# Turning the mixing stage's operands with DMA transfers in place of TensorE transposes, in a decoder layer

## The chip, the cores and the metric

One core of one Trainium2 chip runs the whole layer in one launch. The metric is the device time of one execution in microseconds (us). Every time below is from the profile and the trace of one profiled execution, or from the timed runs where it says so.

## The reference, cut to what matters

The layer takes 2048 tokens (32 sequences of 64) of 512 features and adds three blocks to x. The change touches the first; the other two are cross attention with 32 heads, and a gated feed-forward block on 4-bit weights.

```python
def _L0_attn_ref(x):                       # called as x = x + attn(layernorm(x))
    f = jnp.fft.rfft(xh, axis=-1)          # along the 512 features of a row
    corr = jnp.fft.irfft(f * jnp.conj(f), n=L, axis=-1)
    top_k = int(FACTOR * math.log(L))      # 6
    weights, delay = jax.lax.top_k(corr, top_k)
    tmp_corr = jax.nn.softmax(weights, axis=-1)
    idx = (init_index + delay[..., None]) % L
    pattern = jnp.take_along_axis(xh, idx, axis=-1)
    return jnp.sum(pattern * tmp_corr[..., None], axis=-2)
x = x + _L0_attn_ref(_layernorm(x))
x = x + _L0_xattn_ref(_layernorm(x), ctx_4096, ...)
x = x + _L0_ffn_ref(_layernorm(x), ...)
```

## The kernel before

The kernel has three stages, `mixing_phase`, `attention_phase` and `ffn_phase`, one after the other. Everything is done in pairs of float16 halves, `hi` and `lo`, of which three products are summed (`split_mm`, L94), so that each operand is split after it is made: `hi` is a copy rounded to float16, `lo` what is left.

**Mixing.** The 2048 rows are cut into 8 pieces of 256 rows (two tiles of 128). They belong in turn to two streams, 0 and 1, four pieces each. The Fourier transforms are matrix products with tables (`fwd`, `inv`). For these the operand must lie with the features on the partitions, so it is turned first. A piece goes through these steps:

- *first:* VectorE takes the row statistics and the reciprocal root (L503 to L514), ScalarE normalises (L393) and makes `xs1` hi (L425), POOL makes `lo` (L294; VectorE at L538 for the very first piece). TensorE turns the rows: 16 transposes of 128x128 (`turn`, L313) into the PSUM tile `low`. ScalarE (L470) and VectorE (L625) copy them into `rowsT`.
- *front:* TensorE transforms (48 products, L94 into `high`). ScalarE copies and squares (L407, L409), VectorE adds (L544), ScalarE and VectorE split the power spectrum (`pw`, L419 and L555). TensorE makes the correlations (L353 into `low`); ScalarE copies them out (L431); VectorE finds the top six (L575, L579); ScalarE takes exponentials (L452); VectorE keeps six of them (L590); the softmax weights are split into `xs2` (L456 hi, L601 lo). TensorE turns these too (16 transposes), and ScalarE (L467) and VectorE (L620) copy them into the same `rowsT`.
- *back*, one half-turn later: TensorE transforms the weights; VectorE multiplies with the rows' spectrum (L550 to L564), ScalarE and VectorE split the result (`ys`, L437, L523), TensorE transforms back (the inverse, 24 products, L94 into `low`), and VectorE adds to x (L596).
- *late*, another half-turn later: the new x is normalised for the attention stage (L393, L416, L288), turned by TensorE (16 transposes, into the other stream's `low`), and copied by ScalarE (`out_T`, L385) into `xT`. Seven pieces go this way; the last is turned in the attention stage.

**Order.** `half_turns` writes the order out by hand: ten half-turns, 0 to 9, and each engine has its own function `half` that issues its part of up to four pieces:

```python
half(2 * c + 3, (0, c + 1), (1, c), (0, c), (1, c + 1))   # front, back, late, first
half(2 * c + 4, (1, c + 1), (0, c + 1), (1, c), (0, c + 2))
```

Half-turns 3 to 7 have all four parts; 0 has only *first*, 1 and 2 lack some, 8 has no *first*, 9 has only *back* and *late*. Every engine works through its list in order; semaphores tie the lists together. ScalarE's `half` runs: spectra, late rows (normalise, hi), `pw`, first rows (normalise, hi), `ys`, correlations out, exponentials, weights hi, the copy of ctx (L465), copies out. VectorE's: layer norms of both pieces in one chain, power, products, `pw` lo, mixing, top six, weights lo, the additions, copies out. POOL scales ctx (L282), makes the `lo` parts, and splits ctx (L298).

**SP** issues the loads. At the start, in this order: the first 256 rows of x, `fwd`, the next 256 rows, `inv`, the other 1536 rows (L246 to L250), and ctx for both streams (L252); then one ctx piece per half-turn (L256), after the `lo` part of the one before; at the end of the stage the first weights of the attention stage.

**Attention** turns its probabilities by DMA already (`turn_probs`, L747, on SP): each step makes two transposes of 128x512 float16, `hi` and `lo`.

Of the kernel before, what the change touches and what calls it, by code (L numbers as in the profile page):

```python
# [17 lines left out]
F16 = mybir.dt.float16  # L18
# [99 lines left out]
def mixing_phase(g):  # L118
# [16 lines left out]
    with ExitStack() as ctx:  # L135
# [14 lines left out]
        def stream(u):  # L150
# [4 lines left out]
            else:  # L155
# [25 lines left out]
            st.low16 = st.low[:, :, :].bitcast(F16).rearrange("p a (k n) -> p a k n", k=KT)  # L181

            st.ln1, st.ln1_hi, st.ln1_lo, st.t1, st.t1_hi, st.t1_lo, st.dft = (
                sem(f"m{u}_{x}") for x in ("ln1", "ln1_hi", "ln1_lo", "t1", "t1_hi", "t1_lo", "dft"))
# [9 lines left out]
            st.tw, st.tw_hi, st.tw_lo, st.dftw = (sem(f"m{u}_{x}") for x in ("tw", "tw_hi", "tw_lo", "dftw"))  # L194
# [4 lines left out]
            st.ln2, st.ln2_hi, st.ln2_lo, st.t2, st.t2_out = (  # L199
                sem(f"m{u}_{x}") for x in ("ln2", "ln2_hi", "ln2_lo", "t2", "t2_out"))  # L200
# [42 lines left out]
        def _(sp):  # L243
# [5 lines left out]
            sp.dma_start(inv[:, :, :, :], d["inv"]).then_inc(s_inv, 16)  # L249
            sp.dma_start(x1[:, 2 * QT:, :], xv[:, 2 * QT:, :]).then_inc(s_x, 16)  # L250
            for u, st in enumerate(streams):
                sp.dma_start(st.raw[:, :, :], cv[:, :, tokens(u, 0)]).then_inc(st.landed, 16)  # L252
            for c in range(NQ - 1):
                for u, st in enumerate(streams):
                    sp.wait_ge(st.c_lo, c + 1)
                    sp.dma_start(st.raw[:, :, :], cv[:, :, tokens(u, c + 1)]).then_inc(st.landed, 16)  # L256
# [9 lines left out]
        def _(pool):  # L266
# [9 lines left out]
            def half(n, front, back, late, first):  # L276
# [13 lines left out]
                if first and not is_turn(n, 0):  # L290
                    w, cn = first
                    sn = streams[w]
                    pool.wait_ge(sn.ln1_hi, cn + 1)
                    pool.tensor_tensor(sn.xs1[:, 1, :, :], sn.xn[:, :, :], sn.xs1[:, 0, :, :],  # L294
# [9 lines left out]
        def _(pe):  # L304
            def turn(low16, xs, split, at, done, passes=(0, 1)):


                for a in passes:
                    for t in range(QT):
                        if t == 0 or at[t] is not at[t - 1]:  # L310
                            pe.wait_ge(split[a], at[t])
                        for k in range(KT):
                            mm = pe.transpose(low16[:, a, k, t * P:(t + 1) * P],  # L313
                                              xs[:, a, t, k * P:(k + 1) * P], g.ident[:, :])
                    mm.then_inc(done, 1)

# [7 lines left out]
            def half(n, front, back, late, first):  # L324
                if back:
                    w, cb = back
                    sw = streams[w]
                    pe.wait_ge(sw.tw_hi, cb + 1)
                    pe.wait_ge(sw.tw_lo, cb + 1)
# [1318 lines left out]
```

## Time and profile before

| | |
|---|---|
| timed runs, median of 3 | 2006.18 us (2004.49 to 2006.76) |
| profiled execution | 2011.41 us |
| its span, first to last instruction | 2009.4 us |
| its mean granted TensorE clock | 0.99 |
| busy share: TensorE, VectorE, ScalarE, POOL | 96%, 67%, 37%, 18% |
| mixing stage | 0 to 226 us |
| loads of 512 KB of Wq for the attention stage, issue to landing | 4.0 us (median of 16) |

How to read it: PE is TensorE's products, PEld its weight loads, DVE VectorE, ACT ScalarE, POOL GpSimd, SPq the queue of SyncE. L followed by a number is a line of the kernel. In a timeline, a row gives the start and the length in us, the engine, the line, the operation, what it writes and from what, the shapes, how many instructions are merged (x), and in brackets how long the engine had idled before and what released it. A length is that of the instructions from their start to their end; the next may start a little before that end, as they are pipelined. PEclk is the clock that TensorE was granted, 1.00 for 2.4 GHz and 0.50 for 1.2 GHz. The mixing stage is a tenth of the time.

### The profile page before, as it was taken

The numbers are of one execution on the slowest core, as the hardware profiler recorded it, in microseconds if no ns is written. First come the engines' busy times: TensorE is split into PE (matmuls) and PEld (weight loads), VectorE is DVE, ScalarE is ACT, GpSimd is POOL, SyncE is SP. The second block draws the span as 40 slices with busy tenths as digits, with TensorE's granted clock in tenths as the row PEclk, the third lists the DMA queues.
The fourth block names the chain that finished last, engine by engine and source line by source line (L and its number), as shares of the span: only waits on it lengthen the run. The fifth ranks groups of instructions, "written<-read, shape, count | busy, mean of one in ns | idle before, by whom it ended". The sixth has DMA issues, their size and how long they took to land. (4 is left out here: it accounts for less than half of the span.)

```text
span 2009.4 us, 38694 instructions
## 1 busy us (share of the span) xinstructions
PE 1934.5 (96%) x16624; PEld 1096.8 (55%) x16624; DVE 1352.8 (67%) x2466; ACT 743.9 (37%) x1195; POOL 355.8 (18%) x253
## 2 busy tenths in 40 slices
PE   5899799999999999999999999999999998899998
PEld 4666455565555655556555565555655555334443
DVE  4888656666666666666666666765666658787776
ACT  4677323233232323333232323232332323455554
POOL 2333200000000001000010000010000001465665
PEclk8999899999999999999999999999999999999999
DMA  4000221321212121322212121212212110100000
GB/s 157 22 22 12 71 69 28 89 64 48 77 44 73 39 73 43 87 65 55 72 45 78 39 72 42 75 37 59 64 26 66 27 22 12 58 1 22 22 11 32
DMA packets 190475, 101.52 MB, mean 51 GB/s; under 512 B 144736, under 2 KB 176224, under 8 KB 190048
## 3 DMA queue, kind: packets, MB, share of 16 engines
q1 hardware_dynamic: 190304, 99.05, 18.1%
q8 instruction: 131, 2.15, 0.4%
q14 instruction: 40, 0.33, 0.1%
HBM read 75.16 MB, written 7.08 MB: 41 GB/s over the span
## 5 line engine op out<-in xcount | busy, mean ns | idle before, releaser
L94 PE MATMUL out_ps<-wo_split,headsT 128*128 128x512 f16 x1536 | 350.7, 380 | 1.0 <-DVE x L1072 1.0
L94 PE MATMUL proj_ps<-cT,wk_split 128*128 128x512 f16 x1536 | 343.7, 380 | 4.7 <-DVE qT L1024 4.7
L94 PE MATMUL proj_ps<-xT,wq_split 128*128 128x512 f16 x1536 | 343.3, 380 | 4.2 <-DVE wq_split L1016 3.7
L94 PE MATMUL proj_ps<-wv_split,cT 128*128 128x256 f16 x3072 | 346.5, 273 | 0.0
L94 PEld LDWEIGHTS proj_ps<-wv_split,cT 128*128 128x128 f16 x3072 | 295.4, 98 | 36.6
L809 POOL TENSOR_TENSOR bias<-bias,mask 128x512 f32<-128x512 f32 x64 | 84.5, 1321 | 1044.0 <-DMA bias<-in_fside_Bx32xSxS 1044.0
L94 PEld LDWEIGHTS proj_ps<-cT,wk_split 128*128 128x128 f16 x1536 | 150.5, 98 | 187.9 <-issue 5.3
L94 PEld LDWEIGHTS proj_ps<-xT,wq_split 128*128 128x128 f16 x1536 | 150.5, 98 | 186.4 <-DVE wq_split L1016 4.2
L94 PEld LDWEIGHTS out_ps<-wo_split,headsT 128*128 128x128 f16 x1536 | 139.7, 98 | 183.1 <-DVE x L1072 43.3
L1024 DVE SCALAR_TENSOR_TENSOR kT<-proj_ps,kT 128x512 f16<-128x512 f32 x128 | 88.5, 692 | 195.8 <-ACT kT L938 195.8
L1520 DVE SCALAR_TENSOR_TENSOR part<-group_ps,gu_scale,part 128x512 f32<-128x512 f32 x220 | 160.4, 747 | 65.5 <-PE group_ps L1417 30.4
L1024 DVE SCALAR_TENSOR_TENSOR v<-proj_ps,v 128x512 f16<-128x512 f32 x128 | 88.5, 692 | 166.7 <-ACT v L938 166.7
L1417 PE MATMUL group_ps<-xT,gu_int 128*128 128x512 f16 x704 | 182.8, 381 | 9.6 <-DVE part L1520 5.1
L1024 DVE SCALAR_TENSOR_TENSOR qT<-proj_ps,qT 128x512 f16<-128x512 f32 x128 | 88.3, 691 | 123.2 <-ACT qT L938 123.0
L1072 DVE SCALAR_TENSOR_TENSOR x<-out_ps,x 128x512 f32<-128x512 f32 x256 | 169.4, 683 | 0.0
L938 ACT ACTIVATE kT<-proj_ps 128x512 f16<-128x512 f32 x128 | 76.4, 597 | 243.1 <-PE proj_ps L94 243.1
L938 ACT ACTIVATE v<-proj_ps 128x512 f16<-128x512 f32 x128 | 76.4, 597 | 224.8 <-PE proj_ps L94 224.8
L1432 PE MATMUL down_ps<-wd_split,inner 128*128 128x512 f16 x528 | 143.7, 384 | 4.3 <-POOL inner L1569 2.5
L938 ACT ACTIVATE qT<-proj_ps 128x512 f16<-128x512 f32 x128 | 76.3, 597 | 168.6 <-PE proj_ps L94 168.3
L1417 PEld LDWEIGHTS group_ps<-xT,gu_int 128*128 128x128 f16 x704 | 66.5, 98 | 100.3 <-DVE part L1520 16.9
L944 ACT ACTIVATE exps<-scores 128x512 f32<-128x512 f32 x64 | 40.4, 631 | 207.5 <-DVE scores L1041 207.5
L949 ACT ACTIVATE probs<-exps 128x512 f16<-128x512 f32 x64 | 40.3, 630 | 162.0 <-DVE exps L1054 162.0
(151 smaller groups left out, 2174.6 us busy)
## 6 DMA issues: line engine op xcount, KB each, us to landing
bias<-in_fside_Bx32xSxS SPq DMA_DIRECT2D x64, 256.0 KB, 3.0
room<-in_L_xattn_Wq SPq DMA_DIRECT2D x16, 512.0 KB, 4.0
room<-in_L_xattn_Wk SPq DMA_DIRECT2D x16, 512.0 KB, 5.0
room<-in_L_xattn_Wv SPq DMA_DIRECT2D x16, 512.0 KB, 6.0
room<-in_L_xattn_Wo SPq DMA_DIRECT2D x16, 512.0 KB, 6.7
gu_raw<-in_gu_q SPq DMA_DIRECT2D x11, 512.0 KB, 4.4
out<-x SPq DMA_DIRECT2D x16, 256.0 KB, 2.0
x<-in_x SPq DMA_DIRECT2D x1, 3072.0 KB, 17.2
```

Of the source, the lines that this page charges most:

```text
L94: mm = eng.matmul(out, lhs(a, k), rhs(b, k), start=(first and n == 0 and m == 0), stop=(last and n == end and m == len(PASSES) - 1))
L809: pool.tensor_tensor(rows, rows, mask[:, c * NG:(c + 1) * NG, :], ALU.add).then_inc(s_biasmask, 1)
L938: act.activation(proj_target(w, c, h, 0), proj_ps[:, h, :], ACT.Copy, scale=proj_scale(w)).then_inc(s_proj_hi, 1)
L944: act.activation(e[:, :, :], s[:, :, :], ACT.Exp).then_inc(s_exp, 1)
L949: act.activation(ps[:, c % 2, 0, :, :], e[:, :, :], ACT.Copy).then_inc(s_prob_hi, 1)
L1024: dve.scalar_tensor_tensor(proj_target(w, c, h, 1), proj_ps[:, h, :], proj_scale(w), proj_target(w, c, h, 0), ALU.mult, ALU.subtract).then ...
L1072: dve.scalar_tensor_tensor(rows, out_ps[:, t % 2, :], 2.0 ** -(SH_V + SH_W), rows, ALU.mult, ALU.add).then_inc(s_added, 1)
L1417: mm = pe.matmul(group_ps[:, at % BANKS, :], g.gu_int[:, j, b, :], xT[:, a, b % KT, c * CH:(c + 1) * CH], start=(a == 0), stop=(a == 1))
L1432: mm = pe.matmul(down_ps[:, t, :], inner[:, n % RING, a, t * P:(t + 1) * P], wd[:, j, b, :], start=(j == 0 and m == 0), stop=(j == NT - 1 ...
L1520: dve.scalar_tensor_tensor(held(n, b), group_tile(b), scale(n, b), held(n, b), ALU.mult, ALU.add).then_inc(s_dve_out, 1)
```

## The change

In the mixing stage no operand is turned by TensorE any more. SP issues DMA transposes of 128x512 float16 straight from `xs1` or `xs2` into `rowsT` or `xT`, four for each turn (two tiles, hi and lo), each counted on a semaphore. SP has a `half` of its own with the order ctx load, late rows, first rows, weights. The copies out of PSUM (L385, L467, L470, L620, L625) are gone. TensorE waits for the landings instead, and in the attention stage's first projections for those of `xT`. The waits that used to come through the copies (`low` being free, `xs1` and `xn` being read) are written out. Left out of the diff: the declarations of semaphores (`rows_in`, `weights_in` and `xT_in` are pairs, one each for hi and lo) and of `low16`, the float16 view of `low`. `inv` and the 1536 rows of x are issued by ScalarE after the first rows have landed.

```diff
@@ -246,14 +246,46 @@
             sp.dma_start(x1[:, QT:2 * QT, :], xv[:, QT:2 * QT, :]).then_inc(s_x1, 16)
-            sp.dma_start(inv[:, :, :, :], d["inv"]).then_inc(s_inv, 16)
-            sp.dma_start(x1[:, 2 * QT:, :], xv[:, 2 * QT:, :]).then_inc(s_x, 16)
 ...
                 sp.dma_start(st.raw[:, :, :], cv[:, :, tokens(u, 0)]).then_inc(st.landed, 16)
-            for c in range(NQ - 1):
-                for u, st in enumerate(streams):
-                    sp.wait_ge(st.c_lo, c + 1)
-                    sp.dma_start(st.raw[:, :, :], cv[:, :, tokens(u, c + 1)]).then_inc(st.landed, 16)
+            def turn(dst, xs, a, t, landed):
+                sp.dma_start_transpose(dst, xs[:, a, t, :]).then_inc(landed, 16)
+            def half(n, front, back, late, first):
+                if back:
+                    w, cb = back
+                    sw = streams[w]
+                    if cb < NQ - 1:
+                        sp.wait_ge(sw.c_lo, cb + 1)
+                        sp.dma_start(sw.raw[:, :, :], cv[:, :, tokens(w, cb + 1)]).then_inc(sw.landed, 16)
+                if late:
+                    v, cl = late
+                    sl = streams[v]
+                    for a in range(2):
+                        sp.wait_ge((sl.ln2_hi, sl.ln2_lo)[a], cl + 1)
+                        for t in range(QT):
+                            at = (first_tile(v, cl) + t) * P
+                            turn(g.xT[:, a, :, at:at + P], sl.xs1, a, t, sl.xT_in[a])
+                if first:
+                    x, cn = first
+                    sn = streams[x]
+                    if back:
+                        sp.wait_ge(sn.dftw, BK * (cb + 1))
+                    for a in range(2):
+                        sp.wait_ge((sn.ln1_hi, sn.ln1_lo)[a], cn + 1)
+                        for t in range(QT):
+                            turn(sn.rowsT[:, a, :, t * P:(t + 1) * P], sn.xs1, a, t, sn.rows_in[a])
+                if front:
+                    u, cf = front
+                    st = streams[u]
+                    sp.wait_ge(st.dft, BK * (cf + 1))
+                    for t in range(QT):
+                        for a in range(2):
+                            sp.wait_ge((st.w_hi, st.w_lo)[a], QT * cf + t + 1)
+                            turn(st.rowsT[:, a, :, t * P:(t + 1) * P], st.xs2, a, t, st.weights_in[a])
+            half_turns(sp, half)
@@ -291,6 +323,8 @@
                     pool.wait_ge(sn.ln1_hi, cn + 1)
+                    if cn > 1:
+                        pool.wait_ge(sn.xT_in[1], 16 * QT * (cn - 1))
@@ -302,18 +336,6 @@
         def _(pe):
-            def turn(low16, xs, split, at, done, passes=(0, 1)):
 ...
-                    mm.then_inc(done, 1)
@@ -322,30 +344,27 @@
             def half(n, front, back, late, first):
-                if back:
-                    w, cb = back
-                    sw = streams[w]
-                    pe.wait_ge(sw.tw_hi, cb + 1)
-                    pe.wait_ge(sw.tw_lo, cb + 1)
 ...
                     st = streams[u]
-                    pe.wait_ge(st.t1_hi, cf + 1)
-                    pe.wait_ge(st.t1_lo, cf + 1)
+                    for a in range(2):
+                        pe.wait_ge(st.rows_in[a], 16 * QT * (cf + 1))
 ...
                 if back:
+                    w, cb = back
+                    sw = streams[w]
+                    for a in range(2):
+                        pe.wait_ge(sw.weights_in[a], 16 * QT * (cb + 1))
                     transform(sw, sw.dftw)
-                if late:
-                    v, cl = late
-                    sl = streams[v]
-                    turn(other(v).low16, sl.xs1, (sl.ln2_hi, sl.ln2_lo), [cl + 1] * QT, sl.t2, passes=(0,))
 ...
                     pe.wait_ge(st.pw_lo, cf + 1)
+                    if cf > 0:
+                        pe.wait_ge(st.added, QT * cf)
@@ -353,12 +372,9 @@
                         mm.then_inc(st.correlated, 1)
-                if late:
-                    turn(other(v).low16, sl.xs1, (sl.ln2_hi, sl.ln2_lo), [cl + 1] * QT, sl.t2, passes=(1,))
 ...
                     for t in range(QT):
-                        if late:
-                            pe.wait_ge(sl.t2_out, 2 * cl + t + 1)
+                        pe.wait_ge(sw.corr_out, QT * cb + t + 1)
@@ -366,24 +382,12 @@
                         mm.then_inc(sw.inverse, 1)
-                if front:
-                    turn(st.low16, st.xs2, (st.w_hi, st.w_lo), [QT * cf + t + 1 for t in range(QT)], st.tw)
-                if first:
-                    v, cn = first
-                    sn = streams[v]
-                    if back:
-                        pe.wait_ge(sn.added, QT * cb + QT)
-                    turn(sn.low16, sn.xs1, (sn.ln1_hi, sn.ln1_lo), [cn + 1] * QT, sn.t1)
 ...
         def _(act):
-            def out_T(dst, low16, u, c, a, done, out):
-                act.wait_ge(done, 2 * c + a + 1)
-                act.activation(dst[:, a, :, tokens(u, c)], low16[:, a, :, :], ACT.Copy).then_inc(out, 1)
@@ -422,9 +426,9 @@
                     act.wait_ge(sn.ln1, cn + 1)
+                    if cn > 1:
+                        act.wait_ge(sn.xT_in[0], 16 * QT * (cn - 1))
                     act.activation(sn.xs1[:, 0, :, :], sn.xn[:, :, :], ACT.Copy).then_inc(sn.ln1_hi, 1)
-                if late:
-                    out_T(g.xT, other(v).low16, v, cl, 0, sl.t2, sl.t2_out)
@@ -442,11 +446,11 @@
                     correlations_out(0)
-                if late:
-                    out_T(g.xT, other(v).low16, v, cl, 1, sl.t2, sl.t2_out)
 ...
                         correlations_out(t)
+                    if late:
+                        act.wait_ge(sl.ln2_lo, cl + 1)
@@ -463,12 +467,11 @@
                     act.activation(g.cT[:, 0, :, tokens(u, cf)], st.raw[:, :, :], ACT.Copy).then_inc(st.c_hi, 1)
-                    act.wait_ge(st.tw, 2 * cf + 1)
-                    act.activation(st.rowsT[:, 0, :, :], st.low16[:, 0, :, :], ACT.Copy).then_inc(st.tw_hi, 1)
-                if first:
-                    act.wait_ge(sn.t1, 2 * cn + 1)
-                    act.activation(sn.rowsT[:, 0, :, :], sn.low16[:, 0, :, :], ACT.Copy).then_inc(sn.t1_hi, 1)
+            act.wait_ge(s_x0, 16)
+            act.dma_start(inv[:, :, :, :], d["inv"]).then_inc(s_inv, 16)
+            xv = d["x"].rearrange("b s d -> (b s) d").rearrange("(t p) d -> p t d", p=P)
+            act.dma_start(x1[:, 2 * QT:, :], xv[:, 2 * QT:, :]).then_inc(s_x, 16)
@@ -616,13 +619,6 @@
                     dve.reciprocal(st.rden[:, :], st.den[:, :]).then_inc(st.inverted, 1)
-                    dve.wait_ge(st.tw, 2 * cf + 2)
-                    dve.tensor_copy(st.rowsT[:, 1, :, :], st.low16[:, 1, :, :]).then_inc(st.tw_lo, 1)
-                if first:
-                    v, cn = first
-                    sn = streams[v]
-                    dve.wait_ge(sn.t1, 2 * cn + 2)
-                    dve.tensor_copy(sn.rowsT[:, 1, :, :], sn.low16[:, 1, :, :]).then_inc(sn.t1_lo, 1)
@@ -826,6 +822,10 @@
                     pe.wait_ge(s_wlo[w], i + 1)
+                if w == 0 and i == 0:
+                    for u in range(2):
+                        for a in range(2):
+                            pe.wait_ge(g.s_xT[u][a], 32 * min(c + 1, NCH - u))
```

## Rows read from the trace of the kernel before

**Rows 1.** Windows: one half-turn, then its end: length, busy time (x instructions), PEclk, DMA.

```profile
113.08:137.00 23.92, 21.77 (x181) 15.63 (x182) 19.97 (x50) 17.70 (x29) 9.15 (x5) 1.00 0.07 23
132.50:137.00 4.50, 2.56 (x35) 1.82 (x33) 4.00 (x8) 4.18 (x9) 2.06 (x1) 1.00 0.00 0
```

**Rows 2.** Timeline of TensorE in that half-turn (start, length, instructions, idle time before).

```profile
113.08 10.64 PE L94 MATMUL high<-rowsT,room 128*128 128x256 f16 x96 [0.88 <-DVE rowsT L625]
...
124.00 2.75 PE L353 MATMUL low<-room,ys 128*128 128x512 f16 x12
...
127.41 5.34 PE L94 MATMUL low<-room,ys 128*128 128x512 f16 x24 [0.21 <-DVE ys L523]
...
137.00 10.64 PE L94 MATMUL high<-rowsT,room 128*128 128x256 f16 x96 [0.90 <-DVE rowsT L625]
```

**Rows 3.** Timeline of VectorE, from L559 to just before the next L559.

```profile
123.75 0.69 DVE L559 TENSOR_TENSOR corr<-spec,high 128x512 f32<-128x512 f32 x1 [0.43 <-PE high L94]
...
134.89 0.15 DVE L618 RECIPROCAL rden<-den 128x2 f32<-128x2 f32 x1
...
136.74 2.46 DVE L503 BATCH_NORM_STATS2 mix_stats<-x 128x6 f32<-128x512 f32 x4
...
142.35 0.16 DVE L514 SCALAR_TENSOR_TENSOR mix_offset<-mix_mean_var,mix_rstd 128x4 f32<-128x4 f32 x1
143.55 0.70 DVE L544 TENSOR_TENSOR high<-sq,high 128x512 f32<-128x512 f32 x1 [1.04 <-ACT high L409]
...
146.55 0.69 DVE L555 SCALAR_TENSOR_TENSOR ys<-high,ys 128x512 f16<-128x512 f32 x1
```

**Rows 4.** Tile probsT, attention stage: SP's transposes, ns min/median/max, and time to landing.

```profile
L747 SPq DMA_TRANSPOSE probsT<-probs x128: 1191/1252/1467, 257.9 to 1696.6; - x128
...
DMA to landing us min/median/max: 2.4/2.5/4.1
```

**Rows 5.** Timeline of SP: one pair of these transposes.

```profile
301.58 2.50 SPq L747 DMA_TRANSPOSE probsT<-probs  x2
```

**Rows 6.** Timeline of ScalarE in the same half-turn.

```profile
131.56 0.61 ACT L456 ACTIVATE gu_int<-marked 128x512 f16<-128x512 f32 x1
...
143.44 1.50 ACT L393 ACTIVATE xn<-x,mix_offset,mix_rstd 128x512 f32<-128x512 f32 x2
...
145.94 0.58 ACT L419 ACTIVATE ys<-high 128x512 f16<-128x512 f32 x1
```

**Rows 7.** Timeline of SP at the start: issues of the bulk of x and of ctx.

```profile
2.72 0.75 SPq L250 DMA_DIRECT2D x<-in_x  x1
3.51 6.25 SPq L252 DMA_DIRECT2D gu_raw<-in_ctx_T  x1
```

**Rows 8.** Timeline of ScalarE in half-turns 0 and 1.

```profile
8.99 1.52 ACT L393 ACTIVATE xn<-x,mix_offset,mix_rstd 128x512 f32<-128x512 f32 x2 [6.99 <-DVE mix_offset L514]
...
33.48 0.61 ACT L456 ACTIVATE gu_int<-marked 128x512 f16<-128x512 f32 x1
```

**Rows 9.** Timeline of TensorE: the transforms of half-turns 1 and 2.

```profile
14.78 7.87 PE L94 MATMUL high<-rowsT,room 128*128 128x256 f16 x48 [0.83 <-issue]
...
39.13 12.88 PE L94 MATMUL high<-rowsT,room 128*128 128x256 f16 x96 [0.88 <-DVE rowsT L625]
```

**Rows 10.** Windows: the stretch of the first loads; the last columns are PEclk, DMA, GB/s.

```profile
2.00:22.00 20.00, 9.27 (x60) 7.00 (x61) 9.47 (x38) 4.68 (x6) 0.43 (x1) 1.00 0.99 365
```

**Rows 11.** Timeline of POOL: the second half of stream 1's first rows.

```profile
27.70 2.12 POOL L294 TENSOR_TENSOR xs<-xn,xs 128x1024 f16<-128x1024 f32 x1 [3.35 <-ACT xs L425]
```

**Rows 12.** Windows: the beginning of the transform of half-turn 9.

```profile
208.00:210.00 2.00, 2.00 (x11) 1.40 (x10) 1.65 (x9) 0.00 (x0) 0.78 (x1) 0.50 0.03 8
```

**Rows 13.** Timeline of TensorE in half-turn 9: transform and inverse.

```profile
207.54 7.08 PE L94 MATMUL high<-rowsT,room 128*128 128x256 f16 x48 [1.06 <-ACT rowsT L467]
...
218.31 6.78 PE L94 MATMUL low<-room,ys 128*128 128x512 f16 x24 [1.07 <-DVE ys L523]
```

**Rows 14.** Timeline of VectorE: the last addition of the mixing stage.

```profile
225.12 0.75 DVE L596 SCALAR_TENSOR_TENSOR x<-low,rden,x 128x512 f32<-128x512 f32 x1 [1.75 <-PE low L94]
```

More of the change, by code:

```diff
@@ L180, in stream @@
             st.y = (st.imag, st.real)
-            st.low16 = st.low[:, :, :].bitcast(F16).rearrange("p a (k n) -> p a k n", k=KT)
-            st.ln1, st.ln1_hi, st.ln1_lo, st.t1, st.t1_hi, st.t1_lo, st.dft = (
-                sem(f"m{u}_{x}") for x in ("ln1", "ln1_hi", "ln1_lo", "t1", "t1_hi", "t1_lo", "dft"))
+            st.ln1, st.ln1_hi, st.ln1_lo, st.dft = (sem(f"m{u}_{x}") for x in ("ln1", "ln1_hi", "ln1_lo", "dft"))
+            st.rows_in = [sem(f"m{u}_rows_in{a}") for a in range(2)]
+            st.weights_in = [sem(f"m{u}_weights_in{a}") for a in range(2)]
             st.squared, st.powered, st.pw_hi, st.pw_lo = (
@@ L192, in stream @@
             st.inverted = sem(f"m{u}_inverted")
-            st.tw, st.tw_hi, st.tw_lo, st.dftw = (sem(f"m{u}_{x}") for x in ("tw", "tw_hi", "tw_lo", "dftw"))
+            st.dftw = sem(f"m{u}_dftw")
             st.parts, st.mixed, st.y_hi, st.y_lo = (sem(f"m{u}_{x}") for x in ("parts", "mixed", "y_hi", "y_lo"))
             st.inverse, st.added = sem(f"m{u}_inverse"), sem(f"m{u}_added")
-            st.ln2, st.ln2_hi, st.ln2_lo, st.t2, st.t2_out = (
-                sem(f"m{u}_{x}") for x in ("ln2", "ln2_hi", "ln2_lo", "t2", "t2_out"))
+            st.ln2, st.ln2_hi, st.ln2_lo = (sem(f"m{u}_{x}") for x in ("ln2", "ln2_hi", "ln2_lo"))
+            st.xT_in = g.s_xT[u]
             st.landed, st.scaled, st.c_hi, st.c_lo = (
@@ L304, in _ @@
         def _(pe):
-            def turn(low16, xs, split, at, done, passes=(0, 1)):
[L308 to L314, printed above, removed]
-                    mm.then_inc(done, 1)
             def transform(st, done):
@@ L1609, in build @@
         g.room = ctx.enter_context(nc.sbuf_tensor("room", [P, 4096], F32))
+        g.s_xT = [[ctx.enter_context(nc.semaphore(f"s_xT{u}_{a}")) for a in range(2)] for u in range(2)]
         g.s_pT = ctx.enter_context(nc.semaphore("s_pT"))
```

## The prediction

> **What bounds the kernel now.** TensorE is busy for 96% of the span, but that is an average over three stages, so I went to the stage that the change edits, the first 226 us. The table of windows shows one half-turn of it: 23.92 us, TensorE 21.77 busy, VectorE 19.97, ScalarE 17.70, clock 1.00; in its last 4.5 us TensorE does only the transposes and is busy 2.56 [rows 1]. So there TensorE is not the limit, it waits. The timeline of TensorE repeats exactly: two transforms from 113.08, the correlation from 124.00, the inverse from 127.41, then turns, and the next transforms from 137.00 after a wait for VectorE's copy L625 [rows 2]. What ends last is a circle: transform, mixing, inverse, weights, turn in TensorE, copy out by VectorE, transform.
>
> I measure everything from L, the start of L559 (VectorE's first step after the second transform has ended); here L = 123.75 [rows 3]. It repeats every 23.9 us, from 52.0 (end of half-turn 2's transforms) to 195.4 (123.75 + 3 × 23.9): six periods.
>
> **The steady part.** Removed: 368 TensorE transposes (128 rows, 128 weights, 112 late rows), 30 copies on ScalarE, 16 on VectorE. Added: 92 DMA transposes on SP, at most 12 in a half-turn. What a transpose costs: 128 of the same 128x512 f16 shape already stand in the attention stage, 1.19 to 1.47 us of SP each (median 1.25), and 2.4 to 4.1 (median 2.5) to land [rows 4]; two in a row take 2.50 [rows 5]. I take i = 1.25 and 2.5, as both fill their rows but for single outliers. Four circles then replace the old one:
>
> 1. VectorE and ScalarE. VectorE's last step of the half now ends the chain at L + 11.2 (L618, 134.89 + 0.07 to the next), since L620 and L625, which fill most of the 1.85 us to L503, are gone. Statistics and roots, L503 to the end of L514, take 142.51 - 136.74 = 5.77, to L + 17.0 [rows 3]. ScalarE normalises the late rows, splits them and only then writes pw: 143.44 to L555 at 146.55 is 3.1; with 0.1 of hand-over and 0.64 of L555, the next L is at 17.1 + 3.1 + 0.64 = L + 20.85 [rows 3, 6]. L544 doesn't delay it: it comes 6.55 after the transforms begin (143.55 - 137.00), and those begin at L + 10.1 (circle 3) [rows 2, 3].
> 2. Weights. The first are ready at L + 8.42 (131.56 + 0.61) [rows 6]; four issues of 1.25 put the last at 8.5 + 3.75, landed at L + 14.75. The second transform starts then, and L follows its start by 5.43 (123.75 - 113.08 - 5.24, half of the pair's 10.47 pitch): L + 20.2 [rows 2, 3].
> 3. Rows. The late rows' first half is split 2.6 after the normalising begins, L + 19.75. SP issues four late and four first transposes, the last at + 7 × 1.25, landed at L + 31.0; POOL's second halves, 2.1 each, come before their turn. Two transforms later, 5.24 + 5.43, is the L after next: 41.7, or 20.85 a half-turn.
> 4. SP itself. All twelve, weights last, land at 19.75 + 12i + 1.25, and L follows 5.43 later: 26.4 + 12i for two half-turns, so 13.2 + 6i = 20.7 each.
>
> So T = 20.9, a gain of 3.0 in each of six: **-18.0**. With i = 1.47, the dearest row, circle 4 gives 22.0; that is the upper end (-11.4); circle 1 holds the lower end at 20.85.
>
> The other edits here. The wait for `added` ahead of the correlation and that for `corr_out` ahead of the inverse concern work of the half-turn before. ScalarE's new wait ahead of the exponentials (behind it stand the weights, and all that waits for them) is for POOL's late split, done at L + 1.0 (19.75 + 2.1 - 20.85); the exponentials come behind inverse inputs, correlations and maxima, after the inverse has begun at L + 3.66. The two waits for late rows landed concern the half-turn before. The ctx load on SP stands behind the last weights at L + 13.5, as its own wait ends near there. All nothing, covered by 15 us until the next use. The first correlations gain nothing: VectorE orders them.
>
> **The start.** Bulk of x and inv move to ScalarE, after the first rows have landed. One such issue takes 0.75 on SP, and 6.25 where the queue was full [rows 7]. ScalarE starts its first work at 8.99 after 6.99 idle [rows 8]; between the landing and that lie VectorE's statistics and roots, 5.77 for four tiles [rows 3] and over 4 for these two, so two short issues are covered; if that cover goes, up to 2.5 us are late. The first transforms start at 14.78 now [rows 9]. The DMA engines are 0.99 busy from 2 to 22 us at 365 GB/s [rows 10], and SP's own queue holds 3 MB ahead of the first transposes. Without any conflict these go out from 8.99 + 2.6 = 11.6 and the last lands at 11.65 + 3.75 + 2.5 = 17.9; behind everything, 22 + 1.4 (their own 0.5 MB) + 1 = 24.5. Saturation speaks for neither end; I take 21.5, 6.7 late. Then half-turn 1 has only one stream, and there the change frees a wait: the first weights come 19.3 after the first transform (33.48 + 0.61 - 14.78) [rows 8, 9], the last land 25.6 after it, while stream 1's rows, split by 29.82 [rows 11], 15.0 after it, land at 19.1, so that its transform (12.88 for two here, 6.44 each [rows 9]) runs ahead of them. L comes 25.6 + 6.44 + 0.2 = 32.2 after the first transform, where it was 39.13 + 12.88 - 14.78 = 37.2: 5.0 back. Together **+1.7** (ends -1.9 and +4.7).
>
> **The end.** Half-turn 9 has no front, so nothing hides the turn. Its transform started at 207.54, L + 12.1; now its weights land at L + 14.75, and TensorE idles from the inverse's end at L + 9.0. Clock: already with transposes in that gap it fell to 0.50 [rows 12] and the transform took 7.08 instead of 5.24 [rows 2, 13]. I take 7.6 (7.08 to 10.5, all of it at half clock). Then 3.65 to the inverse, 6.8 to the last addition and 0.75 for it [rows 13, 14]: 14.75 + 7.8 + 3.65 + 6.8 + 0.75 = 33.8 after L, where it was 225.87 - 195.45 = 30.4: **+3.4** (ends +2.9 and +6.3). The weight loads behind the last late rows on SP go out some 10 us before the stage ends and land in 4; the attention stage's waits for them and for x turned cost nothing.
>
> **Sum:** -18.0 + 1.7 + 3.4 = -12.9. The profiled execution took 2011.4, so 1998.5; it stands 5.2 above the median of the runs, 2006.2, and from that the forecast is **1993.3**.
>
> **A rule against it.** A DMA transpose of 128x512 takes 1.25 us of its queue, 0.31 for each 128x128 [rows 4]. The Trainium skill (VectorE: DVE Perf Modes, The three transpose paths) lists 1309 ns for a 128x128 by DMA against 390 on TensorE, and advises TensorE where PSUM will do. By that figure, as an estimate, i would be 5.2 and the sum some 129 us slower, 2135. By the rows it is four times too dear for this shape.
>
> **The rivals.** *Slower: SP becomes the bound.* No row shows more than two transposes in a row; in runs of twelve each might wait for the one ahead of it. T = 13.2 + 6i; with 5 us lost at the ends, the change loses from T = 23.1, i = 1.65. At i = 2.0 T is 25.2: 6 × 1.3 + 5.1 = +12.9, 2019; at 2.5, each waiting for the landing of the last, +31, 2037. Against it: 128 issues, none above 1.47, and pairs with no gap. 0.13, of which 0.01 for the rule above. *Somewhat dearer transposes,* i = 1.47: -11.4 + 5.1, 2000: 0.08. *No change: the clock falls in every half-turn,* as TensorE then has two bare gaps of about 1 us around the inverse. That costs the transform 1.8 [rows 2, 13], T = 22.7, -7.2 + 5.1, 2004. Against it: 132.5 to 137.0 is 43% idle and keeps clock 1.00 [rows 1]. 0.09. *It doesn't do what it says,* SP's fixed order (late, first, weights) holding a ready transpose back: this is in circles 3 and 4, already at their limit, and is the first rival's mechanism at a smaller i.
>
> **How the numbers follow.** Forecast 0.70, its own range 1989 to 1999 (start and end at their ends). The range takes in the dearer transposes, 1988 to 2003, leaving out the slower rival and part of the clock's. This kernel's runs tell 0.2% apart: below 2002.2 faster (0.70 + 0.08), above 2010.2 slower (0.13), the rest between.
>
> **What would show it.** L559 every 20.9 us; SP's transposes at 1.25 and 2.5, also eight in a row; the first transform at 21.5; the last half-turn's transform 14.8 after L; the stage over near 213 instead of 226, and all behind it as before. The forecast is wrong if issues lengthen in runs, if TensorE's clock is under 1.00 between half-turns 3 and 8, or if the first rows land past 24.5.

## The result

The kernel with the change takes **2003.78 us** (median of 20 executions, 2000.28 to 2006.38), the kernel before 2006.18 (20 executions, 2002.77 to 2008.87). The ratio is 0.9984 with a 95% interval of 0.9978 to 0.9990, a gain of 2.0 to 4.4 us, in the main under the 0.2% at which the chances were divided. The forecast was 1993.3 with a range to 2003: the median lies 0.8 above its upper end.

The profiled execution took 2006.07 with a span of 2004.3, where it was 2011.41 and 2009.4. The mixing stage ends at 221.87, not 225.87: 4.0 of the forecast 12.9 are there. Behind it 1782.4 us are left, where there were 1783.5. That rest is the same code in every kernel below and scatters from 1778 to 1784, so the kernels are compared by their mixing stage, each from its one profiled execution, cut into the prediction's three pieces:

| us | first transform | L of half-turn 2 | six periods, mean | last L to end | stage end |
|---|---|---|---|---|---|
| before | 14.78 | 52.05 | 23.90 | 30.4 | 225.87 |
| forecast | 21.5 | 53.7 | 20.9 | 33.8 | 213 |
| after | 25.15 | 57.76 | 21.72 | 33.8 | 221.87 |

The miss of 8.9 is thus 4.1 in the start, 6 × 0.82 = 4.9 in the steady part, and nothing in the end.

### The steady part

Timeline of VectorE, kernel after: L559 has become L562. The first and the last L of the six periods, and the last addition.

```profile
57.76 0.69 DVE L562 TENSOR_TENSOR corr<-spec,high 128x512 f32<-128x512 f32 x1 [0.61 <-PE high L94]
...
188.06 0.69 DVE L562 TENSOR_TENSOR corr<-spec,high 128x512 f32<-128x512 f32 x1 [0.61 <-PE high L94]
...
221.12 0.75 DVE L599 SCALAR_TENSOR_TENSOR x<-low,rden,x 128x512 f32<-128x512 f32 x1 [1.75 <-PE low L94]
```

Before, the six periods were 23.89 to 23.92 (one L stands in [rows 3]). Now the six periods are 21.24, 22.51, 21.30, 21.68, 22.09 and 21.49, mean (188.06 - 57.76) / 6 = 21.72. Periods of one fixed order that lie 1.3 us apart are a reason to look for something that the order doesn't contain.

Windows, kernel after: the six periods, the loads at the start, and a stretch of the last half-turn's transform (columns as in [rows 1], then DMA share and GB/s).

```profile
57.76:188.06 130.30, 112.27 (x793) 76.15 (x792) 111.17 (x278) 82.60 (x147) 54.45 (x24) 1.00 0.47 91
4.00:24.00 20.00, 0.00 (x0) 0.00 (x0) 9.55 (x37) 3.86 (x4) 2.77 (x1) 1.00 1.04 352
204.00:206.00 2.00, 2.00 (x11) 1.40 (x10) 0.00 (x0) 1.97 (x3) 0.00 (x0) 0.50 0.04 8
```

The granted clock is 1.00 over all six periods: the rival in which it falls there didn't come. TensorE is busy 112.27 of 130.30, less of the time than in [rows 1]: it waits more, and for transfers.

Timelines of SP, then of TensorE, kernel after.

```profile
66.25 5.94 SPq L253 DMA_TRANSPOSE rowsT<-gu_int  x4
...
77.58 5.14 SPq L253 DMA_TRANSPOSE xT<-xs  x4
82.81 5.16 SPq L253 DMA_TRANSPOSE rowsT<-xs  x4
88.07 5.81 SPq L253 DMA_TRANSPOSE rowsT<-gu_int  x4
```

```profile
25.15 7.58 PE L94 MATMUL high<-rowsT,room 128*128 128x256 f16 x48 [25.15 <-DMA rowsT<-xs]
...
73.57 5.40 PE L94 MATMUL high<-rowsT,room 128*128 128x256 f16 x48 [1.58 <-DMA rowsT<-gu_int]
...
96.08 5.40 PE L94 MATMUL high<-rowsT,room 128*128 128x256 f16 x48 [1.35 <-DMA rowsT<-gu_int]
...
203.13 7.34 PE L94 MATMUL high<-rowsT,room 128*128 128x256 f16 x48 [6.08 <-DMA rowsT<-gu_int]
...
214.17 6.91 PE L94 MATMUL low<-room,ys 128*128 128x512 f16 x24 [3.69 <-DVE ys L526]
```

The weights' first transpose goes out at 66.25, L + 8.49, as forecast (L + 8.42 and a hand-over). But the four take 5.94 of SP and not 5.0, and their transform starts at 73.57, L + 15.81 where circle 2 had L + 14.75. The four of the first rows at 82.81 take 5.16. One of the weights' four is long: at 67.48 it holds SP for 2.09. The same stands in all seven half-turns that turn weights up to the last L, always among the weights, 1.93 to 2.31 us long. At each of them lies a transfer of 16 KB that is not the kernel's own.

In the half-turn after the first all twelve transposes stand in one row on SP, late rows, first rows, weights (77.58 to 93.88). The weights go out only behind the first rows, at L + 9.06 (L = 79.01), and their transform starts at 96.08, L + 17.07.

DMA view, kernel after, from 66.00 to 72.40: 40 slices of 0.16 us, digits as in the profile's second part, and the queues.

```profile
DMA  0000000008999500069993000000003999400029
GB/s 0 0 0 0 0 0 0 0 11 171 226 210 222 130 3 0 0 141 226 216 182 16 16 11 11 0 1 0 0 0 75 216 218 219 88 3 0 0 40 214
...
q8 instruction: 1, 0.02, 1.0%
q14 instruction: 1, 0.01, 0.3%
```

Each burst of five slices is one transpose. Between the first and the second lie three empty slices, 0.5 us; between the second and the third eight, 1.3 us. One packet of 16 KB is on a queue of instructions, q8, for 1.02 us from 68.12 on (the view puts a packet down at its start). Such a piece comes once in a half-turn (47.62, 68.12, 90.38, 111.98, 134.02, 156.12, 177.63), each beside the long transpose. That these pieces are TensorE's instructions is shown by experiments 2 and 9. The 8 KB pieces of the other queue, q14, are not the cause of the long ones: those at 111.23, 134.39, 156.13 and 177.85 have none within 3 us. But one at 94.49 stands beside a transpose of the weights, issued at 92.61, that lands after 3.33.

What a piece does to the transposes is plainest at 90.38. DMA view, kernel after, from 90.30 to 92.90 (slices of 0.065 us):

```profile
DMA  0900379999998999971000010101001000157999
GB/s 0 252 0 0 67 161 213 193 224 189 213 213 185 154 64 16 0 0 8 8 8 8 8 12 8 12 8 12 8 16 12 0 0 0 28 87 146 221 181 252
```

The piece (252 at its start) lasts until 91.50. Of the transpose issued at 89.33, 480 of 512 packets of 256 bytes start by 91.32; the other 32, a sixteenth, come one behind the other from 91.49 to 92.29, and only then the next transpose's packets begin. So this transpose lands after 3.77 and not 2.5, and the issue of the next holds SP for 1.93. At 134.02, 156.12 and 177.63 it is the same: 33 or 34 packets start when the piece ends.

### The start

Transposes on SP (L253), kernel after, from 0 to 20 us: ns min/median/max of the issues, and their landing.

```profile
L253 SPq DMA_TRANSPOSE rowsT<-xs x4: 1327/1662/4012, 11.6 to 18.6; - x4
...
DMA to landing us min/median/max: 6.3/10.1/11.1
```

DMA view, kernel after, from 0 to 24 us: share in 40 slices, bytes of each queue (q10 is ScalarE's), the bulk of x with its size and time to landing.

```profile
DMA  0008999999999988999999999999999999999999
...
q1 hardware_dynamic: 3636, 3.61, 48.2%
q10 hardware_dynamic: 1696, 4.19, 47.9%
...
x<-in_x ACTq DMA_DIRECT2D x1, 3072.0 KB, 19.0
```

The first transposes go out at 11.59, just as worked out (11.6), from a queue of SP that has no bulk ahead of them. They land between 21.9 and 24.9, 6.3 to 11.1 later, as the DMA engines are full to the end of the window: the bulk of x, issued at 4.79 on ScalarE's queue, lands at 23.8. The first transform starts at 25.15, beyond the bound of 24.5.

### The profile page after: what moved, and what is told of

The parts are those of the page before. It is cut to its first block and busy times, and to the rows that moved or that the text cites. A ratio compares the mean times of both kernels' runs of the same rounds, so it can differ in the third digit from the quotient of the medians.

```text
span 2004.3 us, 38034 instructions
## 1 busy us (share of the span) xinstructions
PE 1907.0 (95%) x16256; PEld 1072.8 (54%) x16256; DVE 1341.7 (67%) x2450; ACT 716.9 (36%) x1165; POOL 355.3 (18%) x253
## 3 DMA queue, kind: packets, MB, share of 16 engines
HBM read 75.16 MB, written 7.08 MB: 41 GB/s over the span
## 5 line engine op out<-in xcount | busy, mean ns | idle before, releaser
L94 PE MATMUL high<-rowsT,room 128*128 128x256 f16 x768 | 93.2, 285 | 46.4 <-DMA rowsT<-xs 33.8
```

The source lines that it names most:

```text
L94: mm = eng.matmul(out, lhs(a, k), rhs(b, k), start=(first and n == 0 and m == 0), stop=(last and n == end and m == len(PASSES) - 1))
```

## The experiments

**1. The bulk of x held back** until the first rows have landed: its issue stands in ScalarE's `half`, behind `xs1` hi. All else is as in the change.

```diff
+                if is_turn(n, 0):
+                    for a in range(2):
+                        act.wait_ge(streams[0].rows_in[a], 16 * QT)
+                    xv = d["x"].rearrange("b s d -> (b s) d").rearrange("(t p) d -> p t d", p=P)
+                    act.dma_start(x1[:, 2 * QT:, :], xv[:, 2 * QT:, :]).then_inc(s_x, 16)
...
             act.wait_ge(s_x0, 16)
             act.dma_start(inv[:, :, :, :], d["inv"]).then_inc(s_inv, 16)
-            xv = d["x"].rearrange("b s d -> (b s) d").rearrange("(t p) d -> p t d", p=P)
-            act.dma_start(x1[:, 2 * QT:, :], xv[:, 2 * QT:, :]).then_inc(s_x, 16)
```

> The changed kernel, but ScalarE issues the 1536 rows of x only after the first four transposes have landed. In the changed kernel these were issued from 11.6 us on and landed at 21.9 to 24.9, the last three after the bulk of x at 23.8. Theory A, the first transposes wait behind the loads of both queues: the remaining 4 MB of loads are in by about 13, the transposes land near 18, the first transform starts at 18.5 instead of 25.15 and everything behind it comes 6 to 7 us earlier; the six half-turns that repeat stay at 21.7. Rival B, the first transposes are slow by themselves (a first use, SP's queue with 3 MB ahead of them): the first transform stays near 25.

Transposes on SP in the first 20 us (as above), kernel of experiment 1:

```profile
L253 SPq DMA_TRANSPOSE rowsT<-xs x4: 1252/1270/1322, 11.6 to 15.6; - x4
...
DMA to landing us min/median/max: 2.5/2.5/3.3
```

The first transform starts at 18.27, not 25.15; L of half-turn 2 comes at 49.51, the stage ends at 213.20. The ratio to the kernel before is 0.9942 (0.9925 to 0.9959). The periods stay as they were, 21.66. So the whole miss of the first transform's start is the bulk's traffic, and the price of four undisturbed transposes was right: the lower bound of 17.9 was missed by 0.4 only.

**2. TensorE's instruction stream moved:** 80 products that nobody reads, ahead of the stage, each with its weight load, 160 instructions. If the pieces are this stream's, they move against the schedule.

```diff
             pe.wait_ge(s_ident, 2)
+            for _ in range(80):
+                pe.matmul(streams[0].high[:, 0, 0:P], g.ident[:, :], g.ident[:, :], start=True, stop=True)
             half_turns(pe, half)
```

> The changed kernel with 80 more products of 128x128 on TensorE at the very start, where it idles until 25 us; the first transform clears what they write. They do no work in the half-turns, but move TensorE's instruction stream by 160 instructions against the 16 KB pieces in which it is fetched (one piece per half-turn on queue 8, 1.02 us in one packet on one DMA engine). Theory A, that packet holds up a transpose of the weights, which in the changed kernel takes 1.9 to 2.3 us of SP once in each half-turn: the fetch now falls where SP issues no transpose, no transpose in half-turns 3 to 8 is above 1.5 us, and the six periods go from 21.72 to 20.9 to 21.1. Rival B, the weights' transposes are dearer because hi and lo alternate on two semaphores, or because of the ctx load behind them: one long transpose stays among the weights and the period stays at 21.7.

Timeline of SP, kernel of experiment 2, then its DMA view from 86.40 to 92.80 (slices of 0.16 us):

```profile
81.33 5.15 SPq L253 DMA_TRANSPOSE rowsT<-xs  x4
86.58 5.15 SPq L253 DMA_TRANSPOSE rowsT<-gu_int  x4
...
171.45 5.99 SPq L253 DMA_TRANSPOSE rowsT<-gu_int  x4
```

```profile
DMA  3999500019996000099971000799820005999302
GB/s 64 211 216 216 109 4 0 0 35 208 226 206 136 8 0 0 18 187 224 214 157 20 0 0 3 154 226 213 189 36 0 0 0 115 226 216 208 55 0 51
```

The pieces now fall at 52.84, 73.42, 94.86, 115.78, 137.26 and 158.56, where SP is idle, and at 176.09. Only the last meets a weights' transpose (175.33, 2.11 long), and there the period is 22.11; the others are 20.91, 21.35, 20.92, 21.32, 21.33. The pauses between bursts are three or four slices throughout. The mean is 21.32, 0.40 under that of the change but above the 20.9 to 21.1 that were expected; the stage ends at 219.02, ratio 0.9974 (0.9962 to 0.9985). That interval overlaps the one of the change, so that the 0.40 rests on the two profiles' periods and not on the timed runs. The rows also give the true pitch of a run: four issues from 81.33 to 86.58 are 1.31 apart, not 1.25.

**3. The same with 40 products.**

> The same with 40 products, 80 instructions. Theory A: the fetch falls near the start of the late and first rows' transposes, one of those eight becomes the long one in each half-turn, none of the weights', and the period is 21.2 to 21.6 by the circle of rows. Rival B: as in the changed kernel, the long one among the weights, 21.7.

One execution, 2004.12. The mean period is 21.53, the stage ends at 221.18. Pieces fall beside weights' transposes at 45.15, 90.20 and 134.67, and beside a rows' transpose at 107.38; the periods that hold the second and the third of these weights' ones are 23.05 and 21.69. It lies between the change and experiment 2, but its pieces came unevenly, so alone it decides nothing; neither of the two expectations came as stated.

**4. inv and the bulk of x back on SP's queue,** ahead of ctx, as in the kernel before: is it the queue or the bytes?

```diff
             sp.dma_start(x1[:, QT:2 * QT, :], xv[:, QT:2 * QT, :]).then_inc(s_x1, 16)
+            sp.dma_start(inv[:, :, :, :], d["inv"]).then_inc(s_inv, 16)
+            sp.dma_start(x1[:, 2 * QT:, :], xv[:, 2 * QT:, :]).then_inc(s_x, 16)
...
-            act.wait_ge(s_x0, 16)
-            act.dma_start(inv[:, :, :, :], d["inv"]).then_inc(s_inv, 16)
-            xv = d["x"].rearrange("b s d -> (b s) d").rearrange("(t p) d -> p t d", p=P)
-            act.dma_start(x1[:, 2 * QT:, :], xv[:, 2 * QT:, :]).then_inc(s_x, 16)
```

> The changed kernel, but inv and the 1536 rows of x are issued by SP in the place where the kernel before has them. Theory A, the transposes wait for the loads in either queue: SP's two ctx issues take 6 and 4 us again, the first transposes are issued from about 13 to 14 on and land after all loads, 24 to 26; the first transform starts within 1.5 us of 25.15, so that the move to ScalarE's queue is worth next to nothing. Rival B, the second queue is what lets bulk packets in between: in one queue the transposes come strictly last, but then run at their own pace of 1.3, and the first transform starts at 27 or later.

Timeline of SP, kernel of experiment 4:

```profile
3.51 6.22 SPq L252 DMA_DIRECT2D gu_raw<-in_ctx_T  x1
9.77 3.61 SPq L252 DMA_DIRECT2D gu_int<-in_ctx_T  x1
13.42 4.04 SPq L255 DMA_TRANSPOSE rowsT<-xs  x1
```

The full queue holds SP's ctx issues for 6.22 and 3.61, so that the first transpose goes out at 13.42, 1.83 later than with the change. Yet in this one execution the first transform starts at 24.92, 0.23 earlier. So the move to another queue, the change's last part, gained nothing: what counts is when the bytes are through. With this the Trainium skill agrees (DMA: Bandwidth & Descriptors, Rules for kernel authors): transfers spread over several engines' queues run interleaved on the same 16 DMA engines, and only time of the issuing engine is saved.

**5. Late rows last,** on top of the 80 products: SP's block of late rows goes, unchanged, from ahead of the first rows to behind the weights. As the rows then leave `xs1` later, ScalarE and POOL wait for the earlier late rows ahead of writing it again, and SP for the last ones at the end of the stage.

```diff
-                if late:
...
                             turn(st.rowsT[:, a, :, t * P:(t + 1) * P], st.xs2, a, t, st.weights_in[a])
+                if late:
...
+                    if cl > 0:
+                        act.wait_ge(sl.xT_in[0], 16 * QT * cl)
```

> The 80 products at the start as before, and SP turns a half-turn's late rows after the weights instead of before the first rows (with the waits that this needs). Nothing is taken away: twelve transposes in each half-turn as before. Theory A, with the fetch out of the way the circle of rows binds, late and first rows one after the other: the first rows now land at about L + 8.3 (ready at L + 1.8, four issues of 1.31, landing 2.5), TensorE's next transforms begin as soon as the inverse has ended at L + 9.0, and all six periods fall to the 20.9 of the VectorE and ScalarE circle, where the kernel with the 80 products alone has 20.91 to 22.11, 21.32 in the mean. Rival B, SP's occupation as such (twelve issues and a load in each half-turn) binds: 21.3 as before.

Timeline of SP, kernel of experiment 5:

```profile
85.81 5.13 SPq L253 DMA_TRANSPOSE rowsT<-gu_int  x4
90.98 5.97 SPq L253 DMA_TRANSPOSE xT<-xs  x4
```

The periods are 20.92, 20.90, 20.90, 20.90, 21.27, 21.29: the alternation of experiment 2 is gone in the first four, and 20.90 is circle 1, forecast at 20.85. SP has the same twelve issues, so what had bound was their order and not their number. The pieces now happen to fall on late rows in four of the half-turns (5.97 for the four here); there they cost nothing in the periods of 20.90. The fifth period, 21.27, has two pieces of q14 beside the first rows (144.24 and 145.50; one of these transposes lands after 3.52), the sixth, 21.29, a piece of q8 beside the weights again (173.40; 2.14 long). All six had been expected at 20.9. Mean 21.03, stage end 215.71, ratio 0.9959 (0.9946 to 0.9973).

**6. TensorE kept busy in the last half-turn,** on top of the 80 products: 24 products that nobody reads ahead of the wait for the weights, 14 ahead of the inverse.

```diff
+            def warm(count, st):
+                for _ in range(count):
+                    pe.matmul(st.high[:, 0:2, :], inv[:, 0, 0, 0:P], inv[:, 0, 0, :], start=True, stop=True)
...
+                    if not front:
+                        warm(24, streams[0])
                     for a in range(2):
                         pe.wait_ge(sw.weights_in[a], 16 * QT * (cb + 1))
...
+                if back and not front:
+                    warm(14, streams[0])
```

> The 80 products at the start, and in half-turn 9 TensorE fills its two waits with products that nobody reads: 24 of 512 columns ahead of the transform, 14 ahead of the inverse. Theory: the clock stays at 1.00 there; the transform takes 5.4 instead of 7.3 and the inverse 5.4 instead of 6.9, so that the time from the last steady L to the stage's end falls from 33.8 to 30.2 to 31. Rival: the clock has other reasons there, and it stays at 33 to 34.

Timelines of TensorE, kernel of experiment 2, then of experiment 6:

```profile
199.23 8.28 PE L94 MATMUL high<-rowsT,room 128*128 128x256 f16 x48 [6.02 <-DMA rowsT<-gu_int]
211.20 7.03 PE L94 MATMUL low<-room,ys 128*128 128x512 f16 x24 [3.69 <-DVE ys L528]
```

```profile
194.49 5.34 PE L341 MATMUL high<-room 128*128 128x512 f16 x24
200.67 5.40 PE L94 MATMUL high<-rowsT,room 128*128 128x256 f16 x48 [0.83 <-DMA rowsT<-gu_int]
...
209.76 5.34 PE L94 MATMUL low<-room,ys 128*128 128x512 f16 x24 [0.67 <-DVE ys L536]
```

The transform takes 5.40 and not 8.28, the inverse 5.34 and not 7.03 (7.34 and 6.91 with the change). From the last L to the end it takes 30.2, where experiment 2 took 34.8. One execution: 1997.13.

**7. Experiments 1, 2 and 5 together.**

> The three moves together: bulk of x after the first transposes, 80 products at the start, late rows after the weights. If the causes add: the first transform at 18.3, L of half-turn 2 at 49.3, six periods of 20.9, the stage over at 208 to 209 instead of 221.9 with the change and 225.9 before; ratio to the kernel before 0.991. If they don't (the fetch falls elsewhere as the start is shorter), periods of 21.3 and 0.993.

First transform at 18.19, L of half-turn 2 at 50.35, mean period 21.00, 34.3 to the end, stage end 210.72, where 208 to 209 was expected. Ratio 0.9927 (0.9914 to 0.9941).

**8. All together:** experiment 1, late rows last, the last half-turn filled as in experiment 6, and products that nobody reads in the waits of half-turns 0 and 1 (44 ahead of the first transform, 14 on each side of the first correlations); those also move the stream, in place of the 80.

```diff
...
+            pe.wait_ge(s_fwd, 16)
+            pe.wait_ge(streams[0].ln1_hi, 1)
+            for _ in range(44):
+                pe.matmul(streams[1].high[:, 0, :], fwd[:, 0, 0, 0:P], fwd[:, 0, 0, 0:2 * P], start=True, stop=True)
             half_turns(pe, half)
```

> The same moves, and TensorE's waits in half-turns 0, 1 and 9 filled with products that nobody reads (44 of 256 columns from the time the first rows are split, 14 and 14 of 512 columns around the first correlations, 24 and 14 in half-turn 9; these also stand for the 80). Theory: the clock is 1.00 from the first transform on, which takes 5.4 instead of 6.7, the first correlations 2.8 instead of 4.2, half-turn 2's transforms 10.7 instead of 13.0, the last two stages of half-turn 9 as in the run with the end filled: 5 to 8 us less than with the three moves alone, ratio 0.987 to 0.989. Rival: the filling delays the work behind it, and nothing is gained over the three moves.

Timeline of TensorE, kernel of experiment 8:

```profile
18.65 5.40 PE L94 MATMUL high<-rowsT,room 128*128 128x256 f16 x48
...
36.73 12.23 PE L94 MATMUL high<-rowsT,room 128*128 128x256 f16 x96 [3.56 <-DMA rowsT<-xs]
...
189.53 5.40 PE L94 MATMUL high<-rowsT,room 128*128 128x256 f16 x48 [0.97 <-DMA rowsT<-gu_int]
```

The first transform takes 5.40 where experiment 7 has 7.28, the last 5.40 where it has 7.60. The pair of half-turn 2 takes 12.23 (13.35 there): the wait of 3.56 ahead of it was left bare, the granted clock is 0.87 over the pair, and it is slower than the 10.64 of [rows 2]. The mean period is 20.90, the end 30.4 as before the change, the stage ends at 204.76, 21.1 before that of the kernel before. The median is **1986.55**, ratio **0.9892** (0.9878 to 0.9906), some 21 us: this version beats both kernels. Against experiment 7 on the same chip the medians differ by 6.7 us.

**9. 128 products ahead of the stage,** 256 instructions and nothing else. If the pieces have 256 instructions each, this gives one piece more, and all later ones fall where they fell without any.

> The changed kernel with 128 products at the start, that is 256 instructions, one 16 KB piece of TensorE's stream exactly, where 80 freed the weights. Theory A, what counts is where in the half-turn the piece is fetched: the phase is that of the changed kernel again, one of the weights' transposes takes 1.9 to 2.3 us in each half-turn and the mean of the six periods is 21.6 to 21.8. Rival B, it was the products themselves (their work at the start, the clock, a shift of the whole stage in time): no long transposes among the weights and 21.3, as with 80.

Timeline of SP, kernel of experiment 9:

```profile
67.03 6.15 SPq L253 DMA_TRANSPOSE rowsT<-gu_int  x4
...
110.26 5.75 SPq L253 DMA_TRANSPOSE rowsT<-gu_int  x4
```

There is one piece more, at 12.69, and the long transposes are back among the weights of every half-turn, at 48.38, 68.26, 91.42, 112.82, 133.99, 156.15 and 177.50, 1.59 to 2.29 long. The mean period is 21.50, a little under what was expected and 0.18 above that of experiment 2. The ratio is 0.9992 (0.9982 to 1.0002); here the start is late too (26.30), as the piece at 12.69 meets the first transposes. So 1.6 times the products of experiment 2 bring the long transposes back, and with them about half of the 0.40 that it had gained: it is the place of the pieces that costs and not the products. Why the other half stays away is open.

## Why the prediction was wrong, by its own steps

**The start, "Saturation speaks for neither end; I take 21.5": wrong.** The upper end was the likely one, and even 0.65 too low. [rows 10] showed the DMA engines full at 365 GB/s for as long as the loads last, and the loads end where they ended: the last of the kernel before, ctx, lands at 22.8, the bulk of the kernel after at 23.8. A transpose among such loads takes 6.3 to 11.1 to land, not 2.5. Experiment 1 gives the 18.27 without the bulk, experiment 4 shows that its queue is of no account. One of the prediction's own signs of being wrong came here: the first rows land past 24.5, the last at 24.9. It makes 3.65 of the miss; the chain from there to L, 32.6 where 32.2 was forecast, makes another 0.4.

**"I take i = 1.25 and 2.5, as both fill their rows but for single outliers", and T = 20.9: wrong in two terms.** Circle 1 is right: 20.90 where nothing else is in the way (experiment 5), 20.85 forecast. Circles 3 and 4 were priced at the duration of an issue and not at its pitch: in runs they are 1.31 apart, so that seven put 0.42 more on the 41.7, 42.1 for two half-turns, and circle 4 gives the same, 13.2 + 6 × 1.31 = 21.06. Experiment 2 shows 20.91 and 21.35 in turn, 42.26. That is about 0.3 of a period: the mean of the five undisturbed periods of experiment 2 is 21.17. The rest, 21.72 - 21.17 = 0.55, comes with the pieces of instructions, for which the prediction has no term.

The outliers that it set aside were such pieces. Tile probsT, kernel before, from 417.5 to 421 us:

```profile
L747 SPq DMA_TRANSPOSE probsT<-probs x2: 1233/1245/1257, 416.4 to 417.7; - x2
...
DMA to landing us min/median/max: 2.5/3.3/4.1
```

The one that landed after 4.11 was issued at 417.70, with a piece on q8 from 419.67 on; the only other one above 2.7, 4.02, was issued at 1421.57, with a piece at 1423.58; the dearest issue, 1.47 at 1259.96, has one at 1259.83. With one or two transposes in a step that was rare there. In the mixing stage, four weights' transposes in every half-turn and a piece about once in each, it became the rule.

**Circle 4 and the rivals: the price held, SP's order bound.** The slower rival, which needed i above 1.65, didn't come: an issue takes 1.27 in runs, its pitch is 1.31. By the Trainium skill's price (VectorE: DVE Perf Modes, The three transpose paths: 1309 ns for 128x128) a transpose of this shape would take four times that, 5.2 us, as an estimate. The trace disagrees: 1.27 of SP for the whole 128x512. But the rival "SP's fixed order holding a ready transpose back", which the prediction took as contained in its circles 3 and 4, did come. In four of the six periods (22.51, 21.68, 22.09, 21.49) the weights go out right behind the first rows, and with a long issue among them the second transform waits for their landing to L + 17.07, 16.24, 16.65 and 16.05: circle 4 with the piece (and in 22.51 the one of q14 at 94.49). In the other two (21.24, 21.30) it waits to L + 15.81 and 15.86, where 14.75 was forecast: circle 2 with the piece. Experiment 5 has the same number of issues in another order, and 20.90.

**The clock in the steady part:** 1.00, as forecast. **The waits priced at nothing:** right as far as the profile shows; ScalarE's two issues at the start took 0.39 and 0.45, and its first work began at 8.96, where it was 8.99 [rows 8].

**The end: right in its sum, by parts that cancel.** 33.8 forecast and 33.8 measured, by its own rows: transform at L + 15.07 (14.75 forecast), 7.34 long (the sum has 7.8, its text 7.6), at a clock of 0.50 from 204 to 206, inverse 6.91 (6.8). Experiments 2 and 5, with the same end, took 34.8 (its transform 8.28 long) and 33.1, so that it is known to about 1 us. Of the +3.4, 3.0 are the later landing (L + 15.07 for 207.54 - 195.47 = 12.07), and only 0.4 are longer products: the clock was lost there before the change too (7.08 and 6.78 [rows 13]). So the 4.6 that experiment 6 takes from experiment 2's 34.8 are a loss that both kernels have, and more than the change had cost.

**What would have cut the miss:** the upper bound for the start, 24.5, and the pitch would have given 41.7 + 0.42 for two half-turns, 21.06 each: (21.06 - 23.90) × 6 + 4.7 + 3.4 = -8.9. Of the other 4.9, 6 × (21.72 - 21.06) = 4.0 lies in the periods. Its size could not be read from the trace of before, as it depends on where the pieces fall; that it was there to be priced could: a landing 1.6 later puts circle 2, as an estimate, at up to 20.2 + 1.6 = 21.8, past circle 1.

**Not settled:** why a sixteenth of the packets waits for the piece. That it does is shown at 90.38; that they are the packets of the one DMA engine, of 16, which is busy with the piece fits the number, but the trace doesn't name engines.

## What to carry to other kernels

A transfer that takes the place of work on an engine has a price in an idle machine and another in a loaded one: read the DMA share of the stretch in which it will run, and where loads fill it, hold back those that nothing needs yet instead of moving them to another queue. Before you set the outliers of a row aside, look at what stands beside them in the DMA queues: what is rare where it was measured can come in every period elsewhere. When a fixed schedule shows uneven periods, look in the DMA queues for traffic that is not the kernel's; transfers with slack (here the late rows) are the ones that can meet it for nothing, and they belong behind those that somebody waits for. Where TensorE waits and loses its clock, products that nobody reads can keep it: in the last half-turn they saved 4.6 us, more than the change had cost there.

## What was unexpected of the hardware

- TensorE's instructions came as DMA pieces of 16 KB, one packet of some 0.9 to 1.6 us, about one in a half-turn. In the kernel after, 32 to 34 of the 512 packets of a transpose waited for the end of such a piece in four cases: it landed after 3.8 to 4.2 us and not 2.5, and the next issue took 1.9 to 2.3 us of SP and not 1.27. 160 more instructions ahead of the stage took the period from 21.72 to 21.32, 256 gave 21.50.
- Transposes issued among saturating loads (DMA share 1.04) landed after 6.3 to 11.1 us, alone after 2.5 to 3.3.
